# A grouped-attention stage with its order of work, its layer norm and the places of its quotients changed, and a transfer moved ahead of weight loads

## The diff under test

The two shifted-row transfers of tiles 0 and 1 are now issued together, ahead of the next weights. The residual sum and the layer norm of the fourth stage are made tile by tile within the third stage of the second layer, and their results are kept in the buffer of that stage's output. The two halves of the normalised rows are turned separately, the second one within the first groups of work. In the loop over the groups, the order on every engine is rewritten: all products with the values are on GpSimd, and six of the eight of a group are summed in the group's own step. The sums over the exponentials are taken four rows at a time. The inverse sums and the quotients are written to two banks of PSUM, the quotients in two parts, instead of to SBUF. The turning of the last stage's weights moves from behind the last group into its step. The loops over the two layers on VectorE and GpSimd are written out.

```diff
@@ -30,11 +30,11 @@
 I4, R4 = 16, 64
 GROUPS = 2 * G4
 
-RING_D = (("q", 0), ("q", 2), ("q", 4), ("q", 6))
-RING_P = (("v", 0), ("q", 1), ("v", 1), ("v", 2), ("q", 3), ("v", 3), ("v", 4), ("v", 5), ("q", 5), ("v", 6), ("v", 7), ("q", 7))
-QK_D, QK_P = [u for x, u in RING_D if x == "q"], [u for x, u in RING_P if x == "q"]
-PV_D, PV_P = [u for x, u in RING_D if x == "v"], [u for x, u in RING_P if x == "v"]
-SLOTS4 = {RING_D: 3, RING_P: 3}
+RING_D = (("q", 2, 0), ("q", 4, 0), ("q", 6, 0), ("q", 0, -1))
+RING_P = (("v", 6, 1), ("q", 3, 0), ("v", 7, 1), ("v", 0, 0), ("v", 1, 0), ("v", 2, 0), ("q", 5, 0), ("v", 3, 0),
+          ("v", 4, 0), ("q", 7, 0), ("v", 5, 0), ("q", 1, -1))
+QK_D, QK_P = (0, 2, 4, 6), (1, 3, 5, 7)
+SLOTS4 = 3
...
+        sm4, o4, ow4 = take(8, 2, C4), take(2, 8, 2, 64), take(8, 2, 64)
...
-        h4 = prods[:, 0:2].rearrange("p a b c d -> p (a b c d)").rearrange("p (s d) -> p s d", s=16)[:, 0:B]
...
+        quot4 = banks[:, 4:6].rearrange("p b n -> p (b n)")
+        rsm4 = quot4[:, 3 * D:4 * D].rearrange("p (i c) -> p i c", c=C4)
+        HALVES4 = ((0, 6), (6, 8))
...
@@ -408,6 +393,7 @@
                 sp.wait_ge(s2_f, l * (B * T) + B)
                 stage3(l, 0)
                 sp.wait_ge(s2_f, (l + 1) * (B * T))
+                stage3(l, 1)
                 if l + 1 < LAYERS:
                     attention_weights(l + 1)
                 else:
@@ -417,7 +403,6 @@
                         for d in range(D4):
                             at = 64 * half + C4 * d
                             sp.dma_start(wo4[at:at + C4], rows[d]).then_inc(w4_in, 16)
-                stage3(l, 1)
                 piece_in(l * (T - 2))
...
-            def turn4(t):
+            def turn4(q, t):
 
                 pe.wait_ge(s4_h, t + 1)
-                if t >= 2:
-                    pe.wait_ge(s4_hT, t - 1)
-                for s in range(B):
-                    mm = turn(bank[2 * (t % 2) + s // 2][:, (s % 2) * D:(s % 2 + 1) * D], h4[:, s])
+                if t >= 2 or q == 1:
+                    pe.wait_ge(s4_hT, 8 * q + t - 1)
+                for half in range(2):
+                    mm = turn(bank[4 * q + t % 2][:, half * D:(half + 1) * D], F0[:, t, 2 * q + half])
                 mm.then_inc(s4_hps, 1)
...
+            def s4(n):
+                sums4(n, 0)
+                project4(n + 1, 0)
+                sums4(n, 1)
+                out4(n - 2)
+                sums4(n, 2)
+                if n == GROUPS - 1:
+                    turn_w5(0)
+                sums4(n, 3)
+                if n == 0:
+                    turn4(1, 4)
+                if n == GROUPS - 1:
+                    turn_w5(1)
+                project4(n + 1, 1)
+                project4(n + 1, 2)
+                sums4(n, 4)
+                if n == 0:
+                    turn4(1, 5)
+                if n == GROUPS - 1:
+                    turn_w5(2)
+                project4(n + 1, 3)
+                project4(n + 1, 4)
+                project4(n + 1, 5)
+                sums4(n, 5)
+                if n == 0:
+                    turn4(1, 6)
+                if n == GROUPS - 1:
+                    turn_w5(3)
+                project4(n + 1, 6)
+                project4(n + 1, 7)
+                sums4(n, 6)
+                if n == 0:
+                    turn4(1, 7)
+                if n == GROUPS - 1:
+                    turn_w5(4)
+                turn_o(n - 1)
+                sums4(n, 7)
+                if n == GROUPS - 1:
+                    turn_w5(5)
 
             for t in range(T):
-                turn4(t)
+                turn4(0, t)
                 if t > 0:
                     if t == 1:
                         pe.wait_ge(w4_in, 144)
                         pe.wait_ge(s4_wp, 1)
+                        pe.wait_ge(s3_f, LAYERS * T + 1)
                     pe.wait_ge(s4_hT, t)
                     project4(0, t - 1)
             pe.wait_ge(s4_hT, T)
             project4(0, T - 1)
-            s4(0, A=True, C=False, W=True)
-            s4(1, A=True, C=False, W=True)
-            s4(2, A=True, C=True, W=True)
...
+            def stats4(t):
+                dve.wait_ge(s4_x2, t + 1)
+                if not (isinstance(t, int) and t == 0):
+                    hold(dve, s4_mv, t, held)
+                for s in range(B):
+                    i = dve.bn_stats(st4[:, s], X[:, t, s])
+                i.then_inc(s4_st, 1)
+
+            def mean4(t):
+                if not (isinstance(t, int) and t == 0):
+                    dve.wait_ge(s4_h, t)
+                hold(dve, s4_st, t + 1, held)
+                for s in range(B):
+                    i = dve.bn_aggr(mv4[:, s], st4[:, s])
+                i.then_inc(s4_mv, 1)
+
+            def norm4(t):
+                dve.wait_ge(s4_rs, t + 1)
+                for s in range(B):
+                    i = dve.tensor_scalar(F0[:, t, s], X[:, t, s], mv4[:, s, 0:1], rs4[:, s, 1:2], ALU.subtract, ALU.mult)
+                i.then_inc(s4_h, 1)
+
+
...
+                    if l == LAYERS - 1 and not (isinstance(t, int) and t == 0):
+                        if j == 3:
+                            stats4(t - 1)
+                        if j == 4:
+                            mean4(t - 1)
+                        if j == 5:
+                            norm4(t - 1)
...
+            def values4(n, u):
+
+                if not 0 <= n < GROUPS:
+                    return
+                dve.wait_ge(s4_v, 8 * n + (u + 1))
+                if n >= 2:
+                    dve.wait_ge(s4_ow, 2 * (n - 1))
+                src = prodP[slot4(RING_P, "v", n, u)].rearrange("p i x j -> p (i x j)")
+                dve.tensor_reduce(o4[:, n % 2, (2 * u) % 8:(2 * u) % 8 + 2, u // 4],
+                                  src.rearrange("p (x j i) -> p i x j", j=I4, i=2), AX_X, ALU.add).then_inc(s4_o, 1)
+
+            def total4(n, z):
+
+                if not 0 <= n < GROUPS:
+                    return
+                dve.wait_ge(s4_e, 8 * n + (2 * z + 2))
+                if n >= 1:
+                    dve.wait_ge(s4_rcp, n)
+                four = sc4[:, 4 * z:4 * z + 4].rearrange("p i c j -> p (i c j)")
+                dve.tensor_reduce(sm4[:, (4 * z) % 8:(4 * z) % 8 + 4, z // 2].rearrange("p (u i) c -> p u i c", i=2),
+                                  four.rearrange("p (u c j i) -> p u i c j", u=2, j=I4, i=2),
+                                  AX_X, ALU.add).then_inc(s4_sum, 1)
+
+            def inverse4(n):
+
+                if not 0 <= n < GROUPS:
+                    return
+                dve.wait_ge(s4_sum, 4 * n + 4)
+                if n == 0:
+                    dve.wait_ge(s4_hT, 2 * T)
+                else:
+                    dve.wait_ge(s4_x, 2 * n)
+                dve.reciprocal(rsm4, sm4.rearrange("p a h c -> p (a h) c")).then_inc(s4_rcp, 1)
+
+            def divide4(n, part):
+
+                if not 0 <= n < GROUPS:
+                    return
+                lo, hi = HALVES4[part]
+                dve.wait_ge(s4_rcp, n + 1)
+                if part == 0:
+                    dve.wait_ge(s4_o, 8 * n + 8)
+                else:
+                    dve.wait_ge(s4_ow, 2 * n + 1)
+                o = o4[:, n % 2, lo:hi].rearrange("p a h (d c) -> p (a h) d c", d=D4)
+                dve.tensor_tensor(quot4[:, 0:(hi - lo) * 2 * 64].rearrange("p (i d c) -> p i d c", d=D4, c=C4), o,
+                                  rsm4[:, 2 * lo:2 * hi].unsqueeze(2).broadcast_to([P, 2 * (hi - lo), D4, C4]),
+                                  ALU.mult).then_inc(s4_on, 1)
+
+            def weigh4(n, part):
+
+                if not 0 <= n < GROUPS:
+                    return
+                lo, hi = HALVES4[part]
+                dve.wait_ge(s4_on, 2 * n + part + 1)
+                if n > 0 and part == 0:
+                    dve.wait_ge(s4_ops, n)
+                dve.tensor_tensor(ow4[:, lo:hi], quot4[:, 0:(hi - lo) * 2 * 64].rearrange("p (a h e) -> p a h e", h=2, e=64),
+                                  QK[n % H4][:, 3].rearrange("p (h a e) -> p a h e", h=2, e=64)[:, lo:hi],
+                                  ALU.mult).then_inc(s4_ow, 1)
+
...
-                    flat = "p a h (d c) -> p (a h) d c"
-                    dve.wait_ge(s4_rcp, n)
-                    dve.wait_ge(s4_o, 8 * n)
-                    dve.tensor_tensor(o4.rearrange(flat, d=D4), o4.rearrange(flat, d=D4),
-                                      sm4.rearrange("p a h c -> p (a h) c").unsqueeze(2).broadcast_to([P, I4, D4, C4]),
-                                      ALU.mult).then_inc(s4_on, 1)
-                    dve.wait_ge(s4_on, n)
-                    if C:
-                        dve.wait_ge(s4_ops, n - 1)
-                    dve.tensor_tensor(ow4, o4, QK[:, (n - 1) % H4, 3].rearrange("p (h a e) -> p a h e", h=2, e=64),
-                                      ALU.mult).then_inc(s4_ow, 1)
...
+            def s4(n):
+                sub4(n, 0)
+                keys(n, 2)
```

(198 more changed lines are left out.)

320 lines of the change are left out of this document (86 added, 234 removed).

## The computation

```python
# one of DEPTH = 2 layers ahead of the grouped attention, its second half
x = x + o @ wo
h = shift_token(x)              # half of each row comes from the row before
h = (h - mu) / jnp.sqrt(var + 1e-05) * lg + lb
a, g = jnp.split(h @ w1 + b1, 2, axis=-1)
x = x + (a * gelu(g)) @ w2 + b2

# the grouped attention: H = 16 rows of a reshaped chunk attend to each other
qkvw = x @ w_qkvw               # x here is the layer norm of the stream
q, k, v = (shp(q), shp(k), shp(v))
attn = softmax(q @ k.swapaxes(-2, -1) * HD ** -0.5)
o = (attn @ v).swapaxes(1, 2).reshape(B, S, dim)
return o * w.reshape(B, S, dim) @ w_out
```

## Where the time went without the edit

| | |
|---|---|
| median of 3 runs | 2520.02 us (2513.65 to 2520.22) |
| the profiled execution, its own time | 2513.13 us |
| span in the profile | 2511.3 us |
| TensorE busy | 2326.6 us (93%) |
| VectorE busy | 1700.1 us (68%) |
| GpSimd busy | 1582.0 us (63%) |
| ScalarE busy | 1031.2 us (41%) |
| mean granted TensorE clock | 0.972 of full speed |

### Its profile

One profiled execution on the slowest core, in us unless ns is written; L12 is line 12 of the kernel. 1 busy time (PEld: TensorE's weight loads), 2 busy tenths in 40 slices (PEclk: granted clock), 3 DMA queues, 4 the chain that ended last, 5 costly groups with the idle time before them and its releaser, 6 DMA issues.

```text
span 2511.3 us, 36601 instructions
## 1 busy us (share of the span) xinstructions
PE 2326.6 (93%) x10980; PEld 1471.2 (59%) x10980; DVE 1700.1 (68%) x3209; ACT 1031.2 (41%) x2701; POOL 1582.0 (63%) x1351
## 2 busy tenths in 40 slices
PE   7998899999978999999999969998999899679998
PEld 3555566666655555566666645555555555346665
DVE  4887577777733332677777733334489998978886
ACT  4665466666631111566666621113322232122322
POOL 4775788787831111788888821114499989947764
PEclk9999999999999999999999989998999999889999
DMA  4100000000010111000000010100000000000000
GB/s 151 38 0 10 12 9 11 8 10 8 9 64 20 29 32 54 12 9 10 9 8 8 9 42 16 38 23 4 0 1 1 0 1 37 1 1 17 17 17 17
DMA packets 53247, 47.98 MB, mean 19 GB/s; under 512 B 5864, under 2 KB 50608, under 8 KB 52400
## 3 DMA queue, kind: packets, MB, share of 16 engines
q1 hardware_dynamic: 53168, 47.03, 5.9%
HBM read 23.64 MB, written 6.55 MB: 12 GB/s over the span
## 4 chain that ended last, share of the span: by engine, by line
PE 30%; issue 29%; POOL 25%; DVE 11%; DMA 3%; POOLq 1%; ACT 1%; SPq 0%; DVEq 0%; ACTq 0%
PE bank L614 10%; PE bank L624 6%; POOL arena L1591 5%; POOL arena L1609 5%; POOL arena L1603 5%; PE bank L686 4%; POOL arena L1697 3%; PE bank L463 3%; DVE arena L1342 2%; PE bank L495 2%; DVE arena L303 2%; DMA arena<-F 1%; POOL arena L315 1%; POOL arena L1700 1%; DMA X<-in_x 1%
## 5 line engine op out<-in xcount | busy, mean ns | idle before, releaser
L544 PE MATMUL bank<-arena 128*128 128x512 f32 x768 | 370.9, 608 | 9.0 <-DVE arena L1175 8.0
L1591 POOL TENSOR_TENSOR arena<-arena 128x512 f32<-128x512 f32 x256 | 266.0, 1040 | 169.6 <-DVE arena L1149 169.6
L614 PE MATMUL bank<-arena 128*128 128x512 f32 (+1 forms) x704 | 316.8, 594 | 1.0 <-DVE F L1187 1.0
L880 ACT ACTIVATE arena<-arena 128x256 f32<-128x256 f32 x512 | 256.0, 501 | 73.7 <-DVE arena L1144 71.5
L943 ACT ACTIVATE arena<-bank,arena 128x512 f32<-128x512 f32 x96 | 65.9, 686 | 422.8 <-PE bank L614 422.8
L1259 DVE SCALAR_TENSOR_TENSOR arena<-bank,arena 128x512 f32<-128x512 f32 x96 | 71.6, 748 | 247.7 <-ACT arena L943 247.7
L315 POOL TENSOR_TENSOR arena<-arena,F 128x2048 f32<-128x2048 f32 x47 | 192.2, 4103 | 44.0 <-ACT F L977 42.8
L614 PEld LDWEIGHTS bank<-arena 128*128 128x128 f32 (+1 forms) x704 | 131.3, 188 | 140.8 <-issue 135.3
L624 PE MATMUL bank<-arena 128*128 128x256 f32 (+1 forms) x768 | 185.2, 386 | 27.5 <-DVE arena L1259 27.5
L1138 DVE TENSOR_TENSOR arena<-bank,arena 128x512 f32<-128x512 f32 x256 | 175.0, 683 | 48.2 <-PE bank L514 47.6
L544 PEld LDWEIGHTS bank<-arena 128*128 128x128 f32 x768 | 139.5, 195 | 115.4 <-issue 109.8
(11 more groups left out here) (178 smaller groups left out, 4986.5 us busy)
## 6 DMA issues: line engine op xcount, KB each, us to landing
X<-in_x SPq DMA_DIRECT2D x8, 512.0 KB, 3.9
arena<-F SPq DMA_DIRECT2D x64, 64.0 KB
arena<-F SPq DMA_DIRECT2D x16, 256.0 KB
out<-X SPq DMA_DIRECT2D x8, 512.0 KB, 2.9
arena<-F SPq DMA_DIRECT2D x64, 63.5 KB
arena<-F SPq DMA_DIRECT2D x16, 254.0 KB
arena<-in_wqkv SPq DMA_DIRECT2D x2, 1536.0 KB, 6.7
arena<-in_w SPq DMA_DIRECT2D x2, 1386.0 KB, 6.7
```

The lines of the kernel that those rows point to most:

```text
L544: mm = pe.matmul(dst, s2_hT[:, k], wqkv[:, k, lo:lo + 512], start=k == 0, stop=k == KD - 1)
L614: mm = pe.matmul(bank[b + 2 * (j % 2)][0:n, :], w1[:, k, c:c + n], s3_hT[:, k], start=k == 0, stop=k == KD - 1)
L880: i = act.activation(pr[:, p, h], pr[:, p, h], ACT.Exp, bias=nmx[:, p, h:h + 1], accum_out=sm[:, p, h:h + 1])
L1591: pool.tensor_tensor(pr[:, p], pr[:, p], rsm[:, p].unsqueeze(2).broadcast_to([P, 2, 2 * P]), ALU.mult).then_inc(s2_nm, 1)
```

## Timing with the edit

The kernel now needs 2.8% less time.

The kernel after takes 2448.79 us (median of 4 runs, 2448.3 to 2449.07), against 2519.73 us for the kernel before beside it; the ratio is 0.9724, with a 95% interval of 0.9707 to 0.974. The profiled execution took 2448.74 us, with a span of 2446.7 us and a mean granted clock of 0.981. That of before took 2513.13 us, at the low end of its runs, so the two traces account for 64.6 of the 70.9 us.

The account below looks back on a forecast made before the run. It took the kernel's end to be set in three places: feed-forward starts, the way into the grouped attention, and its loop. Savings of 25, 19 and 22 us sum to 66 us, giving 2454 us, between 2430 and 2488 us.

Parts of the forecast that it names:

- the feed-forward starts: Start of each feed-forward stage: TensorE's waits of 15.4 and 12.1 us nearly all go with the rows first, 25 us saved.
- the way into the grouped attention: From the feed-forward stage's last matmuls to the first product, 39 us: only the last tile's norm stays behind, 19 us saved.
- the loop: Loop over the groups, 447 us: values summed in the group's own step remove part of filling and draining, 22 us saved.
- a little quicker from PSUM: Division in the loop, 1558 ns for 1024 elements: a little quicker from PSUM, but it becomes two instructions.
- GpSimd's idle 44 us: In the loop, GpSimd sits idle 44.0 us ahead of its products with the values, mostly at the start.
- The other side: Loop: buffer waits between VectorE and GpSimd lengthen all eight steps; 10 us each costs 80 us, about 2530 us; slower 0.06.

## Afterwards

### Why the prediction was right in its total and wrong in two of its terms

The prediction gave 2454 us, between 2430 and 2488; 2448.8 us were measured. Its sum was 25 us at the feed-forward starts, 19 on the way into the grouped attention and 22 in the loop, 66 in all. The traces have 10.3, 19.8 and 34.8. So the total came out by luck: the first term was 14.7 us too large and the third 12.8 us too small.

- **The main cause of the outcome** is the loop of the grouped attention, 34.8 of the 64.6 us in the traces: a steady step fell from 51.1 to 48.2 us, and the last group's step with the draining from 96.8 to 84.6 us. Neither the new places of the quotients (in PSUM, TensorE's own memory for sums, and no longer in SBUF) nor the new order of work did it alone. With the quotients put back in SBUF and all else kept, the kernel took 2499.0 us, with a step of 55.4 us; with the quotients in PSUM as the only change, 2509.2 us, with the step unchanged at 51.1. The whole change gives 2448.8.
- **How far the loop's gain is traced to its parts.** From VectorE's first product with keys to the start of the last output matmul the traces have 446.8 us before, 441.2 with the quotients in PSUM, 438.5 with one wait of GpSimd and one of VectorE moved besides, 427.5 with VectorE's first product with keys made one group ahead as well, and 412.0 after the whole change. Kernels with the same loop differ by up to 2.7 us in this. So some 15 us come with the other moves of the new order, and which of them brings them was not tried.
- **Why the place matters: the step that failed.** The prediction took the division to be "a little quicker from PSUM", from 1558 ns for 1024 elements. Where GpSimd stood idle it was no quicker: 1.21 us in SBUF, and 954 and 419 ns for the two parts in PSUM. What counted was GpSimd beside it. An instruction of VectorE with both inputs in SBUF did not run beside a product of GpSimd: in the new order with SBUF, the division of 768 elements took 3668 ns instead of 954, and that of 256 took 2813 instead of 419. The Trainium skill, SBUF — State Buffer, section SBUF: two separate sides, says that VectorE instructions with two SBUF inputs and GpSimd instructions that read SBUF exclude each other, and the later one blocks until the first has ended. The traces agree: a division that began 0.5 us into a product of 4.06 us ended 0.8 us behind it. The kernel before paid little in its steady step (1.22 us for each of the two instructions, the division and the weighting) because GpSimd happened to stand idle there for 2.9 us. Its mean of 1558 ns already held the sign: at 2165 us, with GpSimd busy, the same division took 3.63 us.
- **Why the order matters.** The prediction named GpSimd's idle 44 us as what the order gives back. They fell to 14.4 us, but the steady step did not hang on them: with GpSimd's wait for the projection and VectorE's wait for the output both taken away in the old order (quotients in PSUM), the step stayed at 51.1 us and the kernel at 2508.1 us. In that step TensorE works 46.8 us and stops for 4.3 us: 1.6 us for VectorE's first product of a new group, 1.6 us for VectorE's subtraction and 1.1 us for a product of GpSimd. Making that first product one group ahead, alone, brought 11.6 us and a step of 49.8, so this stop did count. The new order does this, and leaves 1.6 us of stops in 48.2. That TensorE is the engine that sets the step is not shown beyond that: GpSimd is busy 47.0 us of the 51.1 and VectorE 46.7.
- **The shifted rows: right in the mechanism, wrong in the size.** TensorE's waits of 15.4 and 12.1 us were taken to go nearly whole, for 25 us. They fell to 8.2 and 8.2, and with the rows issued behind the weights again the kernel took 11.2 us more. The failed step was to put the whole wait down to the weights queued ahead. The rest was the transfer itself: its 127 partitions moved at about 20 GB/s for some 12 us and held up the transfer behind them. Split into 112 and 15 partitions, the waits vanished and the kernel took 2428.7 us. The Trainium skill, DMA: Bandwidth & Descriptors, section Why a DMA increments its semaphore by 16 and not by 1, says that a transfer from the queue used here runs on the largest number of engines up to 16 that divides its partitions, so that 127 partitions use one. The trace agrees: 20 GB/s against some 400 GB/s for the weights.
- **The way into the grouped attention: right.** 19 us were forecast and the traces have 19.8. With the norm put back behind the feed-forward stage, that stretch grew by 17.8 us and the kernel took 15.6 us more. The prediction counted no cost for making the norm within the stage, and none shows: the stage takes about 254 us with it and without.
- **The other side.** The prediction's way to a slower kernel was a step 10 us longer, since VectorE and GpSimd wait for each other through their buffers. A longer step was a real danger, but by the collision in SBUF and not by the buffers: the new order with the quotients in SBUF had a step of 55.4 us, 4.3 more than the kernel before, and the old order with GpSimd's wait moved had 57.7 us and took 2551.1 us.

### What to carry to other kernels

Where VectorE and GpSimd both work without pause, look for VectorE instructions with two SBUF inputs: compare their longest and shortest times, and put one operand in PSUM before the order is tightened, as a tighter order closes the gaps in which they fitted. When three engines are each busy for over 90% of a step, taking away one engine's wait may only move it, and each engine's work and stops add up to the step, so the sum does not tell which one sets it. Take the waits away one at a time; here the one that counted was TensorE's at the change of group. And before a late transfer is put down to what is queued ahead, read its own rate: 127 partitions cost 20 us here that 112 and 15 did not.

### What the runs showed of the hardware that was not expected

- In the old order with the quotients in SBUF, letting GpSimd start its products 2.9 us earlier made GpSimd and VectorE meet in each step, and cost 6.6 us a step (57.7 against 51.1); the colliding instructions took 4.98 and 4.58 us instead of 1.22 each, and GpSimd's products next to them about 1 us more.
- In the steps of 55.4 and 57.7 us the granted clock was 0.94 on average, and in those of 51.1 us and less it was 1.00. In one of the steps of 55.4 us TensorE stood still for 5.35 us, up to 1996.7 us; the clock fell in this time and was 0.50 from 1997 to 2001 us, which is the lower of its two levels (1.2 GHz). TensorE's work in the step grew from 46.6 to 49.2 us. That this lengthened the step is not shown, as VectorE was busy for 53.6 of its 55.4 us.
- The issue of a transfer of one row took 12.02 us behind a transfer that ran at 20 GB/s, and 0.70 us once that was split. The slow transfer held the queue for the weights too: their first issue came at 743.3 us, and at 733.8 us with the split.
